# Laplacian formed on 128 partitions from two halves of the rows, and panel updates that alternate between two sets of PSUM banks

### Which function is being tuned?

```python
deg = jnp.sum(A, axis=-1)
d_isqrt = jax.lax.rsqrt(deg)
Lap = deg[..., :, None] * jnp.eye(n, dtype=A.dtype) - A
Lap_norm = d_isqrt[..., :, None] * Lap * d_isqrt[..., None, :]
_, U = jnp.linalg.eigh(Lap_norm)
agg = jnp.einsum('bmn,bmd->bnd', U, features)
h = jax.nn.relu(jnp.einsum('bnd,hd->bnh', agg, W0) + b0)
out = jnp.einsum('bnh,oh->bno', h, W1) + b1
ret = jnp.einsum('bnm,bmo->bno', U, out)
```

### What does the change do?

The Laplacian is formed on all 128 partitions. Partition 64h + g holds the rows 64h to 64h + 63 of graph g in the first half of `big_b` (`adj_h`), and the same rows of the graph's transpose in the second half (`adjT_h`), which SP loads from the kernel's input `adjT` behind the constants. Both are scaled on their own; the factor -0.5 goes into one of the vectors of each. Roots of the degrees are copied so that each half has those of all columns. The sum of both is formed in two strips of 32 rows of each half; `lap_ready` rises after each, and SP stores a strip in two transfers (one for each half) and reads it back in two transfers of 32 nodes each. `lap_g` in `big_a` is gone, as are `deg` and `disq`; POOL clears its part of `big_a` on 128 partitions at once, and SP waits for that ahead of the stores.

In the updates the even chunks go to banks 4 to 7 and the odd ones to banks 0 to 3 (`update_bank`). A chunk waits for DVE's reading of the chunk two before, and the second chunk also for `w_column` of the panel's last column.

```diff
-        adj_g = big_b[0:B, :].rearrange("g (i j) -> g i j", i=N)
-        lap_g = big_a[0:B, :].rearrange("g (i j) -> g i j", i=N)
         iota_g = pl["iota"][0:B, :]
...
         HALF = N // 2
+        adj_h, adjT_h = (big_b[:, k * HALF * N:(k + 1) * HALF * N].rearrange("p (i j) -> p i j", j=N) for k in range(2))
         PAIRS = 2 * 8
...
         tri, tau_all, gvec, gs = tri_g[:, 0:2], tri_g[:, 2], gvec_h[0:B], gs_h[0:B]
-        deg = sb("deg", [B, N])
-        disq = sb("disq", [B, N])
         tau_k = sb("tau_k", [N, B])
...
+        update_bank = lambda c, s: s + 4 - 4 * (c % 2)
+
         def v_laplacian(v, st):
-            v.wait_ge(adj_g_in, 16)
+            part = [slice(h * B, (h + 1) * B) for h in range(2)]
+            own_dis, own_deg, dis = gvec_h[:, 0, 0:HALF], gvec_h[:, 1, 0:HALF], gvec_h[:, 2, :]
+            own_neg, dis_neg = gvec_h[:, 3, 0:HALF], gvec_h[:, 4, :]
+            v.wait_ge(adj_g_in, 32)
+            st(v.tensor_reduce(own_deg, adj_h, X, ALU.add))
+            v.tensor_copy(own_dis, own_deg).then_inc(root_wanted, 1)
             v.wait_ge(consts_in, 32)
-            st(v.tensor_reduce(deg[:, :], adj_g, X, ALU.add))
-            v.tensor_copy(disq[:, :], deg[:, :]).then_inc(root_wanted, 1)
             v.wait_ge(root_ready, 1)
-            st(v.reciprocal(disq[:, :], disq[:, :]))
-            diag = big_b[0:B, ::N + 1]
-            st(v.tensor_tensor(diag, diag, deg[:, :], ALU.subtract))
-            st(v.tensor_tensor(adj_g, adj_g, over(disq[:, :], N, 2), ALU.mult))
-            st(v.tensor_tensor(adj_g, adj_g, over(disq[:, :], N, 1), ALU.mult))
-            st(v.tensor_tensor(lap_g, adj_g, adj_g.rearrange("g i j -> g j i"), ALU.add))
-            st(v.tensor_scalar(adj_g, lap_g, -0.5, None, ALU.mult))
-            v.sem_inc(S("lap_ready"), 1)
+            st(v.reciprocal(own_dis, own_dis))
+            for h in range(2):
+                for to in part:
+                    n_dis = st.go(v.tensor_copy(dis[to, h * HALF:(h + 1) * HALF], own_dis[part[h]]))
+            st.after(n_dis)
+            for h in range(2):
+                diag = big_b[part[h], h * HALF:HALF * N:N + 1]
+                n_diag = st.go(v.tensor_tensor(diag, diag, own_deg[part[h]], ALU.subtract))
+            st.after(n_diag)
+            st(v.tensor_tensor(adj_h, adj_h, over(own_dis, N, 2), ALU.mult))
+            st.go(v.tensor_scalar(own_neg, own_dis, -0.5, None, ALU.mult))
+            st(v.tensor_scalar(dis_neg, dis, -0.5, None, ALU.mult))
+            st(v.tensor_tensor(adj_h, adj_h, over(dis_neg, HALF, 1), ALU.mult))
+            v.wait_ge(adj_g_in, 64)
+            for h in range(2):
+                diag = big_b[part[h], HALF * N + h * HALF:2 * HALF * N:N + 1]
+                n_diag = st.go(v.tensor_tensor(diag, diag, own_deg[part[h]], ALU.subtract))
+            st.after(n_diag)
+            st(v.tensor_tensor(adjT_h, adjT_h, over(dis, HALF, 1), ALU.mult))
+            st(v.tensor_tensor(adjT_h, adjT_h, over(own_neg, N, 2), ALU.mult))
+            for c in range(2):
+                rows = slice(c * HALF // 2, (c + 1) * HALF // 2)
+                st(v.tensor_tensor(adj_h[:, rows], adj_h[:, rows], adjT_h[:, rows], ALU.add))
+                v.sem_inc(S("lap_ready"), 1)
...
             d_, e_, tau_ = (tri_h[0:SLOTS, i, :] for i in range(3))
-            v.wait_ge(S("lap_stored"), 16)
+            v.wait_ge(S("lap_stored"), 32)
+            v.wait_ge(S("lap_stored2"), 32)
             st(v.memset(v_rows[:, :, :], 0.0))
...
                         trailing = anode[:, 16 * c:16 * c + 16, b1_:N].rearrange("p (q s) n -> p q s n", s=4)[:, :, s, :]
-                        upd = psum[:, 4 + s, 0:4 * (N - b1_)].rearrange("p (q n) -> p q n", q=4)
+                        upd = psum[:, update_bank(c, s), 0:4 * (N - b1_)].rearrange("p (q n) -> p q n", q=4)
                         v.tensor_tensor(trailing, trailing, upd, ALU.add).then_inc(S("update_read"), 1)
...
                     t.wait_ge(S("tri_started"), 1)
-                    t.wait_ge(S("anode_in"), 16)
+                    t.wait_ge(S("anode_in"), 64)
                 for u in range(size):
...
                     for s in range(4):
-                        if c or k_panel:
-                            t.wait_ge(S("update_read"), 16 * k_panel + 4 * (c - 1) + s + 1)
+                        if c > 1:
+                            t.wait_ge(S("update_read"), 16 * k_panel + 4 * (c - 2) + s + 1)
+                    if c == 1:
+                        t.wait_ge(S("w_column"), b1)
                     for q in range(4):
...
                             rows = slice(32 * s, 32 * s + 2 * size)
-                            ins = t.matmul(psum[:, 4 + s, q * w:q * w + w], left[rows, 4 * c + q, :],
+                            ins = t.matmul(psum[:, update_bank(c, s), q * w:q * w + w], left[rows, 4 * c + q, :],
                                            right[rows, 4 * c + q, b1:N], start=True, stop=True)
...
             a_fold(a)
-            root(1, disq[:, :])
+            root(1, gvec_h[:, 0, 0:HALF])
             a_tridiagonal(a)
...
         def _(p):
-            p.memset(big_a[B:, 0:B * AW + AW], 0.0).then_inc(S("masks_zero"), 1)
+            p.memset(big_a[:, 0:B * AW + AW], 0.0).then_inc(S("masks_zero"), 1)
             p.wait_ge(S("masks_zero"), 1)
...
             sy.dma_start(l3_eps, A["L3_gnn_eps"].rearrange("(a b) -> a b", a=1).broadcast_to([D, 1])).then_inc(S("par_in"), 16)
-            sy.dma_start(big_b[0:B, :], A["adj"].rearrange("g i j -> g (i j)")).then_inc(adj_g_in, 16)
+            for h in range(2):
+                sy.dma_start(adj_h[h * B:(h + 1) * B], A["adj"][:, h * HALF:(h + 1) * HALF, :]).then_inc(adj_g_in, 16)
             sy.dma_start(plane[:, :, :], A["planes"]).then_inc(consts_in, 16)
             sy.dma_start(leafc[:, :], A["leaf_consts"]).then_inc(consts_in, 16)
+            for h in range(2):
+                sy.dma_start(adjT_h[h * B:(h + 1) * B], A["adjT"][:, h * HALF:(h + 1) * HALF, :]).then_inc(adj_g_in, 16)
             row = lambda n: A[n].rearrange("(a b) -> a b", a=1)
...
-            sy.wait_ge(S("lap_ready"), 1)
-            sy.dma_start(lap_dram, adj_g).then_inc(S("lap_stored"), 16)
-            sy.wait_ge(S("lap_stored"), 16)
+            lap_stored = ("lap_stored", "lap_stored2")
+            strips = [[slice(h * HALF + c * HALF // 2, h * HALF + (c + 1) * HALF // 2) for h in range(2)] for c in range(2)]
             sy.wait_ge(S("masks_zero"), 1)
-            sy.dma_start(anode[:, :, 0:N], lap_dram.rearrange("g i j -> i g j")).then_inc(S("anode_in"), 16)
+            for c in range(2):
+                sy.wait_ge(S("lap_ready"), c + 1)
+                for h, rows in enumerate(strips[c]):
+                    sy.dma_start(lap_dram[:, rows, :], adj_h[h * B:(h + 1) * B, c * HALF // 2:(c + 1) * HALF // 2])\
+                        .then_inc(S(lap_stored[c]), 16)
+            for c in range(2):
+                sy.wait_ge(S(lap_stored[c]), 32)
+                for rows in strips[c]:
+                    sy.dma_start(anode[rows, :, 0:N], lap_dram[:, rows, :].rearrange("g i j -> i g j")).then_inc(S("anode_in"), 16)
             sy.wait_ge(S("rows_zero"), 1)
```

### Where does the old version spend its time?

The page is one execution under the profiler, slowest core; times in us unless marked ns, Lnnn a source line. Parts: engine busy times, 40 slices in busy tenths (PEclk is TensorE's granted clock), DMA queues, the critical chain, the costliest instruction groups (busy, mean ns, idle before and its releaser), DMA issues.

```text
span 6891.4 us, 60101 instructions
## 1 busy us (share of the span) xinstructions
PE 2513.4 (36%) x16082; PEld 1640.2 (24%) x16082; DVE 5295.9 (77%) x19524; ACT 1080.2 (16%) x3167; POOL 1129.2 (16%) x1482
## 2 busy tenths in 40 slices
PE   0444444444255371917171154010384000100476
PEld 0112112222132231414051143010373000100354
DVE  5565666566699999999788977999798999999400
ACT  0000000000122313122130021000131000000255
POOL 0000000000054444445422121010331000100000
PEclk9666666655567585857585577555697555555688
DMA  3000000000100000000102003100002000100110
GB/s 84 12 14 25 15 14 15 16 18 21 30 7 7 7 13 7 13 7 0 13 14 43 0 7 69 24 0 0 6 13 93 24 0 0 61 0 0 37 49 13
DMA packets 143486, 136.22 MB, mean 20 GB/s; under 512 B 36541, under 2 KB 128330, under 8 KB 136650
## 3 DMA queue, kind: packets, MB, share of 16 engines
q1 hardware_dynamic: 143178, 132.78, 7.0%
HBM read 106.24 MB, written 26.41 MB: 19 GB/s over the span
## 4 chain that ended last, share of the span: by engine, by line
DVE 70%; PE 17%; DMA 5%; issue 3%; ACT 3%; POOL 1%; SPq 1%; DVEq 0%; ACTq 0%; POOLq 0%; PEldq 0%
PE psum L1799 6%; DVE big_b L1014 3%; DVE big_a L1024 2%; DVE big_a L1022 2%; DVE ms L1025 2%; PE psum L1817 2%; DVE ms L1058 2%; DVE big_b L1057 2%; DVE big_b L615 2%; DVE gvec L345 2%; DVE big_b L628 2%; DVE big_b L1018 2%; DVE big_a L374 1%; DVE big_b L1012 1%; DVE big_b L618 1%
## 5 line engine op out<-in xcount | busy, mean ns | idle before, releaser
L1799 PE MATMUL psum<-big_a 128*32 128x508 f32 (+59 forms) x4032 | 439.9, 607 | 39.5 <-ACT big_a L1762 39.5
L1940 PE MATMUL psum<-plane,big_b 128*128 128x128 f32 x192 | 37.1, 374 | 933.1 <-DVEq L1138 916.7
L1257 DVE RECIPROCAL f_ln<-f_ln 128x16 f32<-128x16 f32 x20 | 5.1, 253 | 428.4 <-ACT f_ln L1366 426.9
L1622 POOL TENSOR_TENSOR big_a<-big_a,plane 128x2048 f32<-128x2048 f32 x28 | 183.1, 6540 | 759.4 <-ACT big_a L1586 625.3
L1930 PE MATMUL psum<-big_b 128*128 128x128 f32 x384 | 68.4, 361 | 652.5 <-ACT big_b L1878 652.5
L1452 PE MATMUL psum<-plane,big_a 128*128 128x128 f32 x192 | 50.2, 430 | 670.7 <-ACT big_a L1373 649.2
L682 POOL TENSOR_TENSOR big_b<-big_b 128x128 f32<-128x128 f32 x615 | 286.5, 466 | 48.2
L1847 ACT ACTIVATE ms<-ms 128x64 f32<-128x64 f32 (+1 forms) x36 | 8.7, 243 | 1797.2 <-DVE ms L1078 1645.5
L677 POOL TENSOR_TENSOR big_b<-big_b 128x512 f32<-128x512 f32 (+1 forms) x164 | 168.4, 1027 | 738.0 <-DVEq L507 728.3
L1961 POOL MEMSET big_b<- 128x2304 f32 x1 | 2.0, 2023 | 1733.3 <-DVEq L396 1733.3
L374 DVE TENSOR_TENSOR big_a<-big_a,psum 128x504 f32<-128x504 f32 (+16 forms) x272 | 98.1, 422 | 238.0 <-PE psum L1817 238.0
(11 more groups left out here) (664 smaller groups left out, 10623.1 us busy)
## 6 DMA issues: line engine op xcount, KB each, us to landing
big_a<-rows_dram SPq DMA_DIRECT2D x4, 4096.0 KB, 12.1
vt<-pairs_dram SPq DMA_DIRECT2D x504, 32.0 KB
big_a<-rows_dram SPq DMA_DIRECT2D x4, 2048.0 KB, 17.7
big_a<-rows_dram SPq DMA_DIRECT2D x2, 3072.0 KB, 14.4
big_b<-rows_dram SPq DMA_DIRECT2D x2, 3072.0 KB, 21.3
big_a<-x SPq DMA_DIRECT2D x16, 256.0 KB, 3.4
big_a<-adjT SPq DMA_DIRECT2D x16, 256.0 KB, 3.7
x_dram<-big_a SPq DMA_DIRECT2D x16, 256.0 KB, 2.4
```

The source lines that it names most:

```text
L1622: ins = p.tensor_tensor(level, q_gram, over(pl[f"upper{s}"], FG, 1), ALU.mult).then_inc(S("level_ready"), 1)
L1799: ins = t.matmul(psum[i * SPAN:i * SPAN + MW, 0, 0:4 * wide], v_masked[:, i, q * MW:(q + 1) * MW], anode[:, g:g + 4, k + 1:N + 2 * u], sta ...
```

### What were the times without the change?

| | us |
|---|---|
| median of 3 runs | 6887.09 (6878.48 to 6890.2) |
| the profiled execution | 6893.13 |
| its span, first to last instruction | 6891.4 |
| DVE busy | 5295.9 (77%) |
| PE busy | 2513.4 (36%) |
| ACT, POOL busy | 1080.2, 1129.2 (16% each) |
| L374, the adds of the updates, busy | 98.1 |

### What was predicted before the run?

DVE and PE handing work back and forth was taken to bound the kernel. Savings of 35.4 (Laplacian) + 85 (updates) = 120 us bring the profiled 6893.1 to 6773, the median to 6767; range 6735 to 6800.

### Faster or slower?

Faster: a run takes 1.6% less time than it did.

| | before | after |
|---|---|---|
| median, us | 6885.28 (6878.48 to 6894.38, 6 runs) | 6773.18 (6766.4 to 6779.89, 6 runs) |
| ratio to before | | 0.9836, 95% interval 0.9824 to 0.9848 |
| profiled execution, us | 6893.13 | 6779.89 |
| span, us | 6891.4 | 6778.1 |

The kernel is 112 us faster. The forecast was 6767 with a range from 6735 to 6800.

What follows compares the result with a forecast made beforehand.

Steps and rivals of the forecast that it cites:

- The DVE passes: Laplacian on 128 partitions: passes of 8.6 us, 55.3 us from 29.05, second strip ready at 84.4, gaining 35.1 us.
- The store and the load: Laplacian's stores and loads back: stores landed at 102.2, loads ending at 122.4, so PE starts 35.4 us earlier in all.
- the reading of L2088: Earlier transfers at L2088, read as halves running one after another at 210 GB/s; each 1.05 MB load priced at 5.0 us.
- Rival (b): Laplacian transfers: the halves do overlap, so constants, stores and loads gain 30 us more, total 6737 us; chance 0.07.
- The updates: End of each of 17 panels: two sets of banks let PE's matmuls and DVE's adds overlap, saving 85 us.
- S: Updates: estimated time of a chunk that follows another on PE without a pause, 1.7 us.
- (c): Updates gain little, as PE and DVE slow each other or don't overlap: 6852 us with nothing gained, 6810 with half; chance 0.12.
- (d): Updates: adds stretch while matmuls write PSUM, making the kernel slower, 6939 us at three times their length; chance 0.03.
- The clock: Updates: granted clock stays at 0.50; the rival, PE rising to the fast level, gave 6750 us, chance 0.18.
- The sum: Whole kernel: Laplacian 35.4 plus updates 85 make 120 us saved, giving a median of 6767 us.

Runs made afterwards that it cites:

- the run with all ports: Kernel after, with each graph's halves on neighbouring partitions, so adjacency, transpose and strips each move in one 128-partition transfer; one load back: 6748.88 us, ratio 0.9798.
- The two experiments on transfers: Kernel after with one 128-partition load back instead of four: 6773.35 us; and with adjacency, transpose and strips also in single 128-partition transfers: 6748.88 us.
- The run of the updates alone: Kernel before with only the two sets of banks for the updates, the Laplacian as before: 6802.69 us, ratio 0.9874.
- the repeat: Kernel after, unchanged, measured once more beside the kernel before on the same chip: 6771.86 us against 6887.48, ratio 0.9834.

### Why was the prediction right?

**The DVE passes.** The term was 55.3 us from the first reduce to the second strip, 84.4. In the timeline the last add ends at 85.25. The big passes came as priced (8.69 and 4.43 against 8.6 and 4.3); the 0.9 us that is over lies in these and in the small operations, of which the four copies took 0.85 together. The start did not move and the transpose was never waited for, with 9.7 us to spare instead of 7.

**The store and the load.** Forecast was PE at 122.4, it came at 121.81. (The prediction's own terms, 101.3 + 4 x 5.0 + 0.8, give 122.1.) The step that carried it was the reading of L2088: halves one after another at 210 GB/s. The four stores took 20.4 us from the first issue to the last landing (80.8 to 85.8 + 15.4 = 101.2), the four loads 20.4 behind them, where 4 x 5.0 was the price. Two small misses cancel by luck: the strips were ready 0.9 us later than priced, and the stores took 1.7 us less than the 22.1 carried over from the earlier trace rows. For the stores and the adjacency the mechanism is shown by the run with all ports. For the loads the price held, but that the halves made it is not shown, since their packets had become smaller than those of the old load, which the prediction did not see. The two experiments on transfers turn it round: one transfer of 128 partitions gains 4.5 us for the load alone, and 28.2 when all of them are of that kind, of which some 4 are the constants that DVE no longer waits for (the adjacency had landed at 2.3 + 22.2 = 24.5, DVE began at 29.00). Rival (b) is out: the second half of the adjacency landed 10 us after the first (2.3 + 22.2 against 1.7 + 12.8).

**The updates.** 85 us were forecast and 85.9 came. Its parts hold too: the second panel 11.4 us (forecast 11.6), the last 7.40 (7.4), S = 1.71 there (1.7), PE's waits for the third and fourth chunks 4.4 in all (3), and the adds unchanged: 0.38 us for four in the last panel, 9.28 for sixteen in the second, where four times 2.38 is 9.52 and the difference is the three starts that now overlap the adds before. The overlap with PE's writes into other banks costs nothing that these rows show, so rivals (c) and (d) are out. The run of the updates alone confirms the term with nothing else changed: 154.6 us. The Trainium skill's report of a kernel in which doubling the PSUM buffers gave no further gain ("TensorE: Matmul & The Clock Gate", § HAM oscillation — how this bites in real kernels) does not carry over: here 81.0 us of waits stood in the trace, and 76.6 of them went.

**The clock.** It stayed at 0.50 through the updates, as the forecast had it. By the Trainium skill, "TensorE: Matmul & The Clock Gate" (§ Part 1: The HAM clock gate), sustained activity releases the clock; PE's 7.00 busy us out of 7.6 in the last panel did not, so the trace does not agree for these matmuls.

**The sum.** 120 us were forecast on the chain up to the last add: 36.1 + 85.9 = 122 came there, and the columns took 3.6 less, which lies within their scatter from trace to trace (1443.2 to 1452.9 where they are not warmed). The profiled execution of after lost 12.3 of that in the stages behind, which the change doesn't touch, and the repeat did not. The two comparisons of medians give 112 and 116, so 4 to 8 us of the forecast gain don't show in the medians, and why stays open. The forecast of 6767 was 5 to 6 us low, within what the runs of one kernel differ by; no step of it failed.

### What carries over to other kernels?

Where two engines take turns over one set of buffers, the view of waits gives a first estimate of what a second set gains: the total that the engine which fills the buffers waits for the other (here 81.0 us, and 85.9 were gained). What comes on top or off is read per stage, from which of the two engines will set the pace. Splitting a transfer into halves of the partitions does not make two transfers at once; put the split where each part still spans all partitions (here: the two halves of a graph on neighbouring partitions), and look in the trace for any transfer of the same form, its packets included, before pricing it. A TensorE that sits idle ahead of a stretch at the slow clock can be given products that nobody reads: here that took 17 to 21 us off the updates, though not in every panel, and 75 off the columns, with no loss elsewhere in the traces.

### What did the runs show of the hardware that was not expected?

In the kernel after the update's matmuls never raised the granted clock in 17 panels, although PE was busy 7.00 of 7.6 us in the last, and they did not hold it at 1.00 when ten products of 128x128 just before had raised it: it fell to 0.50 before the end of every update, in the last panel within the third chunk. Unused products between the columns gave 75 us, at a mean granted clock that rose only from 0.62 to 0.71. A load of the same 4.19 MB moved in packets of 2 KB as one transfer and of 0.5 KB as four transfers of 32 partitions each, and took 16.1 and 20.4 us.
